# Two orders changed in a macaron block: where the second feed-forward run's first layer norms stand, and the order of the halves in the products with V

**Profile.** How to read it: one execution, slowest core, us unless ns; L and a number is a source line. 1 busy time by engine, 2 the same in 40 slices (tenths; PEclk the granted TensorE clock), 3 DMA queues, 4 the chain that set the end, 5 groups by cost and what they waited for, 6 DMA issues and landing times.

```text
span 4706.9 us, 70333 instructions; the slowest of 8 cores (4696.2 to 4706.9 us)
## 1 busy us (share of the span) xinstructions
PE 4241.6 (90%) x25378; PEld 2398.9 (51%) x25378; DVE 2389.0 (51%) x3578; ACT 2119.0 (45%) x3321; POOL 1290.5 (27%) x1172
## 2 busy tenths in 40 slices
PE   1468999999889999999999999999995589999998
PEld 1346666666334444444444444444442456666664
DVE  4788888887543331222123322222222788888874
ACT  3678888887223321111013321011102688888872
POOL 0006666666300000000000000000000056666665
PEclk9699999999999999999999999999997899999999
DMA  7734444443241111101103111110112434444431
GB/s 242 258 118 131 140 139 144 139 131 99 90 137 61 50 36 50 50 27 41 41 32 112 50 36 45 41 41 28 41 36 88 154 122 142 141 144 140 135 108 59
DMA packets 147403, 449.37 MB, mean 95 GB/s; under 512 B 14425, under 2 KB 47193, under 8 KB 143474
## 3 DMA queue, kind: packets, MB, share of 16 engines
q1 hardware_dynamic: 103730, 386.14, 25.8%
q10 hardware_dynamic: 43328, 58.73, 3.7%
HBM read 352.53 MB, written 92.27 MB: 95 GB/s over the span
## 4 chain that ended last, share of the span: by engine, by line
PE 73%; ACT 9%; DVE 9%; issue 4%; DMA 2%; POOL 1%; ACTq 1%; DVEq 0%; POOLq 0%; SPq 0%
PE pma L659 29%; PE po L659 18%; PE po L629 13%; PE pma L580 11%; DVE c_F_y L1035 2%; ACT c_F_y L1281 1%; ACT c_F_out L1342 1%; DVE c_F_y L1038 1%; ACT c_F_k L1299 1%; ACT c_F_y L1346 1%; DVE pma L987 1%; ACT c_F_xe L1290 1%; DVE c_F_ln L1020 1%; ACTq L1240 1%; DVE pmx L994 1%
## 5 line engine op out<-in xcount | busy, mean ns | idle before, releaser
L580 PE MATMUL pma<-c_F_k,c_F_m1T 128*128 128x257 bf16 x8192 | 996.2, 275 | 138.2 <-DVE c_F_y L1038 134.7
L629 PE MATMUL po<-c_F_m2T,c_F_k 128*128 128x512 bf16 x4096 | 962.7, 381 | 58.8 <-ACT c_F_out L1342 57.1
L580 PEld LDWEIGHTS pma<-c_F_k,c_F_m1T 128*128 128x128 bf16 x8192 | 795.6, 98 | 357.8 <-issue 164.9
L1553 POOL TENSOR_TENSOR c_F_tmp<-c_F_y,c_F_s2bc 128x512 f32<-128x512 f32 x470 | 605.0, 1287 | 604.3 <-ACT c_F_k L1299 385.1
L1527 POOL TENSOR_TENSOR c_r_x<-c_r_x,c_a_ob 128x1024 f32<-128x1024 f32 x32 | 75.0, 2345 | 2149.5 <-DMA c_r_x<-x1d 2149.5
L629 PEld LDWEIGHTS po<-c_F_m2T,c_F_k 128*128 128x128 bf16 x4096 | 396.7, 98 | 467.3 <-issue 82.8
L1035 DVE SCALAR_TENSOR_TENSOR c_F_y<-pma,c_convc,c_F_y 128x512 f32<-128x512 f32 x512 | 383.5, 749 | 191.0 <-ACT c_F_y L1281 191.0
L1281 ACT ACTIVATE c_F_y<-pma,c_convb,c_convc 128x512 f32<-128x512 f32 x512 | 397.4, 776 | 138.7 <-DVE pma L987 97.0
L1346 ACT ACTIVATE c_F_y<-c_F_y 128x512 f32<-128x512 f32 x512 | 321.3, 628 | 241.7 <-DVE c_F_y L1038 241.4
L1038 DVE SCALAR_TENSOR_TENSOR c_F_y<-pma,c_convc,c_F_y 128x512 f32<-128x512 f32 x512 | 384.4, 751 | 54.1 <-DVE c_F_y L1035 0.9
L987 DVE TENSOR_TENSOR pma<-pma,c_F_g1bc 128x514 f32<-128x514 f32 x512 | 357.0, 697 | 104.1 <-PE pma L580 101.2
(11 more groups left out here) (240 smaller groups left out, 6058.3 us busy)
## 6 DMA issues: line engine op xcount, KB each, us to landing
c_F_m1T<-m1Td SPq DMA_DIRECT2D x256, 512.0 KB, 3.8
c_F_x<-x_in SPq DMA_DIRECT2D x64, 512.0 KB, 3.9
c_F_x<-x2d SPq DMA_DIRECT2D x64, 512.0 KB, 4.1
c_F_xr<-x_in SPq DMA_DIRECT2D x32, 512.0 KB, 5.8
x1d<-c_F_out SPq DMA_DIRECT2D x32, 512.0 KB, 6.6
c_l_x<-x1d SPq DMA_DIRECT2D x32, 512.0 KB, 3.3
c_r_x<-x1d SPq DMA_DIRECT2D x32, 512.0 KB, 3.4
x2d<-c_r_x ACTq DMA_DIRECT2D x32, 512.0 KB, 2.6
```

The costliest lines, as they stand in the source:

```text
L580: ins = q.e.matmul(pma[G % 2][:, 255 + 257 * h:512 + 257 * h], f_m1T[G // 2 % NM][:, (j % 2 * NDC + dc) * 128:(j % 2 * NDC + dc + 1) * 128 ...
L629: ins = q.e.matmul(po[:, e * 512:(e + 1) * 512].rearrange('p (c n) -> p c n', c=4), f_k2[:, lo:lo + 128], blocks(f_m2T, 4 * e * H + j * 12 ...
L1553: v.tensor_tensor(two(tmp), y, s2, ALU.mult).then_inc(*pool_done.after(run, 'scaled', pair))
```

**Timings so far.**

- time, median of 3: 4733.32 us (4711.19 to 4755.7)
- time of the profiled execution: 4708.54 us
- its span: 4706.9 us
- TensorE busy: 4241.6 us, 90%
- VectorE, ScalarE, GpSimd busy: 51%, 45%, 27%
- granted TensorE clock, mean of the slowest core: 0.973
- TensorE busy, 3590 to 3620 us: 0.93 us of 30, clock 0.52
- VectorE and TensorE busy, 3710 to 3740 us: 27.16 and 19.73 us of 30, clock 1.00
- store of the last block of attention to `x2d`: issued at 3588.12 us, 2.66 us
- eight transposes in a row, 3631.84 us: 1.01 us

**Reference program.**

```python
def bit_linear(x, w):            # x rounded to 8 bits by row, w to -1, 0, 1
    xq = act_quant(x)            # 127 / max|x| of the row, round, and back
    wq = weight_quant(w)
    return einsum('bsd,hd->bsh', xq, wq)

def ffn(x):
    h = bit_linear(x, w1)                            # 1024 -> 4096
    h = silu(depthwise_conv1d(h, conv_w, conv_b))    # 3 taps along the sequence
    return bit_linear(h, w2)                         # 4096 -> 1024

def attn(x):                                         # one head of 1024
    Q, K, V = x @ Wq.T + bq, x @ Wk.T + bk, x @ Wv.T + bv
    return softmax(Q @ K.T / 32) @ V @ Wo.T + bo

x = x + 0.5 * ffn(layernorm(x))
x = x + attn(layernorm(x))
x = x + 0.5 * ffn(layernorm(x))
```

**Patch.** Run 1's loop becomes a generator that attention steps forward. The barrier is gone. Within the 16 blocks of the last sequence, SyncE, ScalarE and VectorE do the steps of G = -32 to -21 (row loads, layer norm of group 0, the edge rows), ahead of the store and the output of the block; GpSimd and TensorE do theirs near the last two blocks. TensorE does the transposes of steps -20 to -12 between the sixteen blocks of K of the last P times V. The edge rows are loaded at G = -22 (in both runs), with an own statistics buffer `F_le`; `m1T`'s first three pairs are loaded at G = -20 once the last scores are done, and `m2T` at G = 0, once the last P times V and its stores are done. In P times V and in the building of V, the three matmuls of a block are each done for both halves of the columns in turn, where before the three of one half stood ahead of the three of the other.

```diff
+SP_STEPS = {5: 3, 7: 2, 9: 3, 11: 2, 15: 1}
+ROW_STEPS = {4: 3, 6: 2, 8: 3, 10: 2, 12: 1, 14: 1, 16: 9}
+PE_STEPS = {4: 1, 6: 2, 8: 2, 10: 2, 12: 2}
+    def steps(head, n):
+        for _ in range(n):
+            next(head)
...
@@ ffn_loads
-        if run:
-            for c in range(NM):
-                m1_pair(c)
         for G in range(-NHC, LAST):
             p, t = divmod(G, NHC)
-            if run and G == -NHC + 20:
+            if run and G == -NHC + 12:
+                q.wait_ge(*sc_done.at(NSEQ - 1, NKC - 1, NKG - 1))
+                for c in range(NM):
+                    m1_pair(c)
+            if run and G == 0:
+                q.wait_ge(*pv_done.at(NSEQ - 1, NKC - 1))
+                for i in range(2):
+                    q.wait_ge(*st_x[i].at('a', NSEQ - 1, NKC - 2 + i))
                 for i in range(4):
                     q.e.dma_start(out=f_m2T[:, i * 8 * D:(i + 1) * 8 * D],
                                   in_=d_mT['w2'][:, i * 8 * D:(i + 1) * 8 * D]).then_inc(*ld_m2.after_dma(run))
...
+            if G < 0:
+                yield
...
@@ tensor_program, and so on each engine
+        head = ffn_matmuls(q, 1)
         product_matmuls(q)
         for s in range(NSEQ):
             key_matmuls(q, s)
-            row_matmuls(q, s)
-        barrier(q, 't', 1)
-        ffn_matmuls(q, 1)
+            row_matmuls(q, s, head)
+        for _ in head:
+            pass
...
+    def three_twice(q, out, stat, mov, first, last):
+        for n, (l, r) in enumerate(((0, 0), (0, 1), (1, 0))):
+            for h in range(2):
+                ins = q.e.matmul(out[:, h * 512:(h + 1) * 512], stat[l], mov[r][:, h * 512:(h + 1) * 512],
+                                 start=first and n == 0, stop=last and n == 2)
+        return ins
...
@@ row_matmuls, values
             for kc in range(NKC):
-                for h in range(2):
-                    ins = three(q, po[:, h * 512:(h + 1) * 512], cols(r_PT, kc * 128, 128),
-                                cols(a_V, kc * D + h * 512, 512), kc == 0, kc == NKC - 1)
+                if (s, i) == (NSEQ - 1, NKC - 1) and kc in PE_STEPS:
+                    steps(head, PE_STEPS[kc])
+                ins = three_twice(q, po, cols(r_PT, kc * 128, 128), cols(a_V, kc * D, D), kc == 0, kc == NKC - 1)
...
@@ row_vectors (row_scalars alike)
+            if s == NSEQ - 1 and i in ROW_STEPS:
+                steps(head, ROW_STEPS[i])
             if i:
                 out(i - 1)
```

More of the change, by code:

```diff
@@ L276, in build @@
     a_r = sb.take('a_r', NKC, F32)
+    r_st = [sb.take(f'r_st{i}', 16, F32) for i in range(2)]
+    f_le = sb.take('F_le', 48, F32)
+    sb.top -= 192
     p_b = {w: sb.take(f'p_b{w}', NDC, F32) for w in 'qkv'}
@@ L281, in build @@
     l_st = [sb.take(f'l_st{i}', 8, F32) for i in range(2)]
-    r_st = [sb.take(f'r_st{i}', 16, F32) for i in range(2)]
     def over(kb, name, n, dtype):
@@ L329, in build @@
     ld_l = [signal('ld_l0'), signal('ld_l1')]
+    ld_rx = [signal('ld_rx0'), signal('ld_rx1')]
     ld_vo = signal('ld_vo')
@@ L341, in build @@
     vec_done, act_done, pool_done = signal('vec_done'), signal('act_done'), signal('pool_done')
-    bar = signal('bar')
-    signals = [ld_const, *ld_w1, *ld_w2, *st_m1, st_m2, ld_m2, *ld_m1, *ld_x, ld_r, ld_e, ld_b, ld_mv, *ld_p, *ld_q, *ld_l, ld_vo, *st_x, st_out, st_mv, *st_q,
+    signals = [ld_const, *ld_w1, *ld_w2, *st_m1, st_m2, ld_m2, *ld_m1, *ld_x, ld_r, ld_e, ld_b, ld_mv, *ld_p, *ld_q, *ld_l, *ld_rx, ld_vo, *st_x, st_out, st_mv, *st_q,
                sum_done, wtr_done, mm1_done, mm2_done, prod_done, at_tr, v_done, q_done, sc_done, pv_done, ffn_tr,
[L345 to L355, removed]
+               vec_done, act_done, pool_done]
+    def steps(head, n):
+        for _ in range(n):
+            next(head)
     def sync_program(q):
@@ L362, in sync_program @@
         q.e.dma_start(out=convb, in_=d_cb).then_inc(*ld_const.after_dma('all'))
-        ffn_loads(q, 0, d_x, d_x1)
+        for _ in ffn_loads(q, 0, d_x, d_x1):
+            pass
+        head = ffn_loads(q, 1, d_x2, d_out)
         for s in range(NSEQ):
             key_loads(q, s)
-            row_loads(q, s)
-        barrier(q, 'y', 1)
-        ffn_loads(q, 1, d_x2, d_out)
+            row_loads(q, s, head)
+        for _ in head:
+            pass
     def ffn_loads(q, run, src, dst):
@@ L379, in x_tile @@
                 q.wait_ge(*vec_done.at(run, 'k1', n - 1, i + 2))
+            elif run:
+                q.wait_ge(*vec_done.at('l r', NSEQ - 1, NKC - 2 + i))
             r = n * TG + i % 4 * 128
@@ L419, in ffn_loads @@
                     x_tile(p + 1, 7)
+            if G == -NHC + 10:
+                if run:
+                    q.wait_ge(*st_x[0].at('a', NSEQ - 1, 12))
+                    q.wait_ge(*st_q[0].at(NSEQ - 1, 14))
+                for s in range(NSEQ):
+                    for b in range(1, GPS):
+                        e, r = 2 * (s * (GPS - 1) + b - 1), s * S + b * TG - 1
+                        q.e.dma_start(out=f_xe[e:e + 2, :], in_=src[r:r + 2, :]).then_inc(*ld_e.after_dma(run))
             if t == 24 and p + 2 < NG:
@@ L518, in key_loads, with row_loads @@
             key_load(q, s, i)
-    def row_loads(q, s):
+    def row_loads(q, s, head):
         for i in range(NKC):
@@ L532, in row_loads @@
                 q.e.dma_start(out=r_q[i % 2][hl], in_=d_q[hl][t]).then_inc(*ld_q[i % 2].after_dma(s, i))
+            if s == NSEQ - 1 and i in SP_STEPS:
+                steps(head, SP_STEPS[i])
             if i >= 2:
@@ L536, in row_loads @@
                 q.wait_ge(*q_done.at(s, 4 * NDC - 1))
-            q.e.dma_start(out=r_x[i % 2], in_=d_x1[t * 128:(t + 1) * 128, :]).then_inc(*ld_x[i % 2].after_dma('r', s, i))
+            q.e.dma_start(out=r_x[i % 2], in_=d_x1[t * 128:(t + 1) * 128, :]).then_inc(*ld_rx[i % 2].after_dma('r', s, i))
             if s == 0 and i == 2:
@@ L544, in tensor_program @@
         q.wait_ge(*ld_const.at('all'))
-        ffn_matmuls(q, 0)
+        for _ in ffn_matmuls(q, 0):
+            pass
+        head = ffn_matmuls(q, 1)
         product_matmuls(q)
@@ L556, in spread @@
             return q.e.matmul(dst, col.to_broadcast([n, 128]), identf[0:n, 0:n], start=True, stop=True)
[L558 to L564, removed]
         for G in range(-NHC, LAST):
@@ L598, in ffn_matmuls @@
                     ins.then_inc(*ffn_tr.after(run, 's2', p - 1))
+            if G == -NHC + 11:
+                if run:
+                    q.wait_ge(*vec_done.at('r T', NSEQ - 1, 4 * NKC - 5))
+                q.wait_ge(*pool_done.at(run, 'k1e'))
+                for dc in range(NDC):
+                    ins = q.e.transpose(ptk[:, dc * NE:(dc + 1) * NE], f_k1tm[0:NE, dc * 128:(dc + 1) * 128],
+                                        ident[0:NE, 0:NE])
+                ins.then_inc(*ffn_tr.after(run, 'k1e'))
+                q.wait_ge(*act_done.at(run, 'k1e'))
+                spread(pst[:, 0:NE], f_le[0:NE, 47:48], NE).then_inc(*ffn_tr.after(run, 'g1e'))
             n = p + 1
@@ L601, in ffn_matmuls @@
                 if t == 12:
+                    if run and n == 0:
+                        q.wait_ge(*vec_done.at('r T', NSEQ - 1, 4 * NKC - 1))
                     if n >= 2:
@@ L754, in values @@
             for dc in range(NDC):
-                for h in range(2):
-                    ins = three(q, v_bank(i)[:, h * 512:(h + 1) * 512], cols(a_K, dc * S + i * 128, 128),
-                                cols(a_vo, dc * D + h * 512, 512), dc == 0, dc == NDC - 1)
+                ins = three_twice(q, v_bank(i), cols(a_K, dc * S + i * 128, 128), cols(a_vo, dc * D, D),
+                                  dc == 0, dc == NDC - 1)
             ins.then_inc(*v_done.after(s, i))
@@ L781, in key_matmuls, with row_matmuls @@
             queries(n)
-    def row_matmuls(q, s):
+    def row_matmuls(q, s, head):
         def scores(i, g):
@@ L798, in transposes @@
             n = 4 * i + b
+            if (s, i, b) == (NSEQ - 1, NKC - 1, 1):
+                q.wait_ge(*act_done.at(1, 'g1e'))
             q.wait_ge(*vec_done.at('r lo' if hl else 'r hi', s, i))
@@ L830, in row_matmuls @@
                         transposes(i - 1, g + 1)
+            if (s, i) == (NSEQ - 1, NKC - 1):
+                steps(head, 12)
             if i == NKC and s + 1 < NSEQ:
@@ L854, in vector_program @@
         v.tensor_scalar(nmagic, magic, -1.0, None, ALU.mult).then_inc(*vec_done.after())
-        ffn_vectors(q, 0)
+        for _ in ffn_vectors(q, 0):
+            pass
+        head = ffn_vectors(q, 1)
         product_vectors(q)
@@ L858, in vector_program @@
             key_vectors(q, s)
-            row_vectors(q, s)
-        barrier(q, 'v', 1)
-        ffn_vectors(q, 1)
+            row_vectors(q, s, head)
+        for _ in head:
+            pass
     def weight_sum(q, w, n):
@@ L940, in col @@
             def col(n):
-                return f_ln[0:rows, n:n + c]
+                return (f_le if key[0] == 'e' else f_ln)[0:rows, n:n + c]
```

(82 more changed lines are left out.)

**Predicted.** TensorE, nearly idle after attention, was taken to wait on the next stage's start and loads, with blocks at VectorE's 3.4 us. Block 6 at 3627 instead of 3681 us saves 54 us from 4733, giving 4679 us, range 4648 to 4712.

**After the run.** Change in run time: -1.1%.

The changed kernel takes 4666.66 us (median of 20 runs) against 4734.51 us, and the ratio to the kernel before is 0.9892, with a 95% interval of 0.9868 to 0.9916. It is faster, by 1.1%, and the interval is clear of 1. The lowest times are 4664.39 and 4711.02 us, 46.6 us apart.

What follows compares the result with a forecast made beforehand.

Steps and rivals of the forecast that it cites:

- The saving behind the last P times V: Start of the stage behind attention: block 6 comes near 3627 us instead of 3681, still held by m2T's some 28 us.
- The work that TensorE keeps: Last attention blocks: 40 transposes at 1.01 us for eight, and the spreads, add about 5 us to the last P times V.
- hides the layer norms, the edges and the m1T loads under matmuls that have ScalarE and VectorE mostly idle: End of attention: the next stage's starting work runs under matmuls, where TensorE streamed without a gap; part of the 54 us gain.
- run 0: First call of the twice-called loop, its first product ahead of attention's P times V; the forecast gave it no cost.
- Later steps are unchanged: Kernel behind block 6 of the stage after attention: nothing changes there, so the gain stays 54 us.
- The order of the halves: P times V matmuls: counted at nothing, as the stream is back to back at 216 ns either way.
- The way to a slower kernel that was named: Attention and matmuls: layer norm steps cost 28 us, alternating banks 30 us, time about 4737 us; slower by over 1%: 0.04.

**Why the prediction was right, and what it missed.**

The forecast was 4679 us, 54 us less than before, in a range of 4648 to 4712. The kernel takes 4666.66 us, and by its ratio of 0.9892 it is 51 us faster (the interval of the ratio makes that 40 to 62 us); the lowest times are 46.6 us apart, and the profiled spans 43.6 us. Direction, size and range hold.

The main cause is that the start of run 1, a chain of short steps between ScalarE, VectorE, GpSimd and the loads in which TensorE idled, now runs under the matmuls of attention's last row blocks. Before, the first product of run 1 started 57.8 us after the last P times V (3586.5 to 3644.27 us), and now it follows at once (3603.17 us). With everything else of the change kept and nothing stepped forward into attention, the gap was 53 us, the part of the kernel behind the last P times V took 1105.6 us instead of 1061.2 (1119.3 before), and the lowest time was 4694.1 us instead of 4664.39. So hiding is worth 44.4 us of the 58.1 us that this part lost. It costs 11.6 us in the row blocks ahead of it (from the first to the last P times V, 1700.7 us without it and 1712.3 us with it), which leaves 32.8 us net. The other 13.7 us come with the missing barrier and the new places of the edge rows and of `m2T`, which no run takes apart.

The steps of the forecast, one by one:

- **The saving behind the last P times V.** Forecast: the sixth block after the first (block 6) comes near 3627 us instead of 3681, with the last P times V ending 5 us later, so 59 us saved behind that end. Measured: 58.1 us (1119.3 to 1061.2 us). This holds, and so does its limit: block 6 waited until 3637.02 us, 34 us behind the last P times V (forecast 35; both came some 10 us later than forecast, as the last P times V ended at 3603.2 us and not near 3592), for its 512 KB of `m1T`. They were issued at 3611.41 us behind 8 MB of `m2T`, issued from 3608.13 to 3609.44 us, and landed 25.36 us later; `m2T` held the queue for 27 us (forecast 28). With `m2T` issued in sixteen pieces between the blocks, the wait went, and this part took 1046.5 us. The Trainium skill, page "DMA: Bandwidth & Descriptors", section "Queues, rings and completion order", says that each DMA engine consumes the descriptors of a ring in their order. The trace agrees: the last 2 MB of `m2T`, issued at 3609.44 us, landed 26.1 us later, at 3635.5 us, and the small load behind them at 3636.8 us.
- **The work that TensorE keeps.** Forecast: transposes and spreads add about 5 us. With the unforeseen stall taken out (next point), the stretch from the first to the last P times V was 1706.1 us against 1701.3 before, so 4.8 us. The total holds, in part by luck. The forecast priced the 40 transposes at 1.01 us for eight, read where the granted clock was 0.51 (3620 to 3650 us of the kernel before). Within the stream they took 0.89 us for the eight of fp32 numbers and 0.45 us for each of four groups of eight of bf16 numbers, 2.7 us together. The transposes of the edge rows, with the copy between them, took another 1.1 us once they did not stall (3541.91 to 3543.05 us); the remaining 1 us is not placed, and the cores of one kernel lie further apart than that.
- **What failed: "hides the layer norms, the edges and the m1T loads under matmuls that have ScalarE and VectorE mostly idle".** ScalarE was idle by its share of the time, but not at the moment that counted. TensorE's transposes of the edge rows stand right behind the last scores, and the copy that they wait for stood behind the four exponentials of the last block in ScalarE's program; it started at 3549.94 us, when they were done. So TensorE, which had streamed without a gap, idled 5.86 us from 3544.5 us, its granted clock fell, and the 96 matmuls behind it took 22.29 us instead of 20.7. The windows of 3530 to 3560 us show it, before and after (busy us and instructions of TensorE, its weight loads, VectorE, ScalarE, GpSimd, then the granted clock, DMA share, GB/s):

```profile
3530.00:3560.00 30.00, 28.52 (x150) 13.54 (x148) 9.42 (x15) 3.01 (x9) 0.00 (x0) 1.00 0.00 1
3530.00:3560.00 30.00, 24.14 (x124) 11.39 (x123) 7.41 (x12) 5.42 (x12) 4.25 (x3) 0.89 0.15 53
```

  With the two copies put ahead of the exponentials, the idle time was 0.49 us, the 96 matmuls took 20.84 us, and the stretch was 6.2 us shorter. A table load of 1.28 us lengthened the wait: the square roots of the layer norm had loaded a table of their own at 3513.72 us, and the exponentials needed theirs again at 3545.97 us. The Trainium skill, page "ScalarE: Activation LUTs", section "What ACT_TABLE_LOAD costs", states about 1283 ns for the load and about 1380 ns for a drain with it; the trace shows the 1.28 us, and the exponential starts 0.02 us behind it (3545.97 + 1.28 to 3547.27), so no drain is visible behind the load here. Nor is one ahead of the two loads of one line between 3600 and 3760 us of the kernel before: ScalarE idled 0.1 us in all before them.
- **What the sum left out: run 0.** "Later steps are unchanged" looked only ahead. The edge rows moved in run 0 as well, from the start to behind the layer norm. The first product of run 0 came at 222.1 us instead of 217.9. In the kernels with the new place it is at 220.9 to 222.2 us, and in the two with the old one at 217.9 and 219.1, medians of cores that lie up to 6 us apart; so the cost is 2 to 4 us. Before, the edge rows had landed when ScalarE came to them at 41.67 us. Now the chain of waits of the changed kernel has their load in it:

```profile
63.84 4.01 DMA c_F_xe<-x_in
67.94 1.16 ACT c_F_sq L1306 x2
```

  TensorE's first transposes of the weights begin at 102.78 instead of 98.84 us. No kernel was run that moves the edge rows of run 0 back alone, so this cause is read from the traces and not shown.
- **The order of the halves.** Forecast: nothing. Alone on the kernel before it gave a ratio of 1.0 (0.9988 to 1.0012), and 96 matmuls took 20.72 us in both orders. This holds.

The gain behind the last P times V was forecast within a microsecond; the two unforeseen costs, 6.2 and about 4 us, account for why the profiled executions differ by 43.6 us rather than 54, and a stretch between the first product and attention that is 1.4 us shorter gives a little back.

The way to a slower kernel that was named, layer norm steps that hold up the outputs (4 us in seven blocks) and slower matmuls (3%), did not come. P times V of one block starts 43.23 us after that of the block ahead of it in the kernel before (3493.68 to 3536.91 us) and also among the layer norm steps of the changed kernel (3457.74 to 3500.97 us), so these steps cost the stream nothing. The 96 matmuls take 20.72 us in both. The line of the kernel before:

```profile
3493.68 20.72 PE po L659 x96
```

**What to carry to other kernels.**

Where a stage ends with one engine streaming and the others idle, the next stage's start can run under it, and is worth at most the gap that it closes (here 44.4 us of a gap of 53 us, as a load became the next limit); subtract what the streaming engine must still do itself, at the price that it has within the stream, and then look for each wait of that engine in the stream, and look at what stands ahead of the awaited instruction in its own engine's order. A large load that is needed late should not be issued at once ahead of small ones that are needed soon in the same queue: in pieces between them, the same 8 MB cost 14.7 us less. And a change to a function that is called twice has to be costed at both calls.

**What the runs showed of the hardware.**

- A short idle time costs more than its length. After 5.86 us of idle TensorE, the 96 matmuls behind it took 22.29 us against 20.72; after 0.49 us they took 20.84. Shorter idle times did it too: in the kernel before, TensorE idled 2.42 and 0.94 us ahead of the last P times V, the first eight transposes between the two took 1.01 us against 0.45 in the stream, the granted clock of 3560 to 3590 us was 0.89, and the 96 matmuls took 22.72 us. In the window of 17 us in which TensorE was busy for 1.51 us, the granted clock was 0.66, between its two levels (2.4 GHz, and 1.2 GHz, which would read 0.5):

```profile
3620.00:3637.00 17.00, 1.51 (x14) 1.09 (x13) 5.88 (x9) 3.98 (x7) 0.00 (x0) 0.66 0.98 356
```

- Matmuls of 512 columns ran at 216 ns each whether the half of the output that they write changed at each one or at every third (20.72 us for 96 in both orders).
- While 8 MB stream in, the core's DMA engines move 356 GB/s at a share of 0.98, and a load of 512 KB behind them takes 25.36 us, where its median in the kernel is 3.7 us.
